# A two-layer sequence model on one core: first-layer steps merged, halved and re-ordered, with a newly searched instruction order

### What is the reference?

```python
# layer 0 attention, twice (global latent, then local window of 32): 16 query heads, 4 key heads of 8
q, k = rope(q, BASE), rope(k, BASE)
q, k = qk_norm(q), qk_norm(k)          # x * rsqrt(mean(x*x) + EPS) over the 8 of a head
x = x + merge_heads(sdpa(q, k, v, mask)) @ wo
x = layernorm(x)
# layer 0 feed-forward: 8 experts, top 2 of a softmax gate, gelu between W1 and W2, + b2
x = layernorm(x + moe(x))
# layer 1 attention: linear and causal, 64 wide, phi(x) = elu(x) + 1
q, k, v = phi(x @ W_q), phi(x @ W_k), x @ W_v
x = layernorm(x + (q @ cumsum(k v^T) / (q . cumsum(k))) @ W_o)
# layer 1 feed-forward ("back"): two blocks of windowed attention (8 heads of 64, window 64)
# and a gated feed-forward of 341 hidden units
```

### Which lines change?

Attention of layer 0: the rotation works on four tiles at a time instead of one, the squares for the query-key norm are taken by ScalarE from the unrotated values, and the low halves of the queries are made in two instructions instead of sixteen. The normalised source is written in two halves, and its transposes, the copy of them and the first products follow by halves. The residual addition ahead of the first norm moves into the local attention. Routing: the counts of tokens for each expert take two products, with a scan on VectorE, and the places are worked out ahead of the biases of the experts. Linear attention: queries and keys are projected together, the values are copied by ScalarE, and the products that don't need the masked scores come first. RUNS and the table of unread products are new (the first run is 227 steps, the last 217; a front has 13 steps fewer).

```diff
 def front_labels():
-        for t in range(NT):
-            add(("rope", a, t), 0, 0.8, 0, 0.8)
+        for t in (0, 4):
+            add(("rope", a, t), 0, 1.7, 0, 1.7)
...
     add(("rk",), 0.8, 1.5)
+    add(("slots",), 0, 5, 0, 5)
+    for t in range(NT):
+        add(("sc", t), 0, 3)
     add(("GT",), 1, 2.5, 1)
     add(("b2",), 2, 3, 0, 1.3)
-    add(("slots",), 0, 4, 0, 4)
-    for t in range(NT):
-        add(("sc", t), 0, 3)
...
 # TensorE, to_t
-                    pe.wait_ge(sg("src"), 5 * b + i + 1)
-                    for t in range(NT):
+                    pe.wait_ge(sg("src"), 10 * b + 2 * i + 1)
+                    for t in range(4):
+                        ins = pe.transpose(place(p, t), src[:, t, :], ident[:, :])
+                    ins.then_inc(sg("half_turned"), 1)
+                    pe.wait_ge(sg("src"), 10 * b + 2 * i + 2)
+                    for t in range(4, NT):
                         ins = pe.transpose(place(p, t), src[:, t, :], ident[:, :])
...
 # TensorE, rk
-                    for t in range(NT):
-                        pe.matmul(p[:, E * NT:E * NT + E], ones_m, both[:, E * t:E * t + E], start=(t == 0), stop=(t == NT - 1))
-                    pe.matmul(p[:, 0:NT * E], tri[:, :], both, start=True, stop=False, skip_group_check=True)
-                    for t in range(NT - 1):
-                        later = p[:, E * (t + 1):E * NT].rearrange("p (t e) -> p t e", e=E)
-                        ins = pe.matmul(later, ones_m, both[:, E * t:E * t + E].unsqueeze(1).to_broadcast([128, NT - 1 - t, E]),
-                                        start=False, stop=(t == NT - 2), skip_group_check=True)
-                    ins.then_inc(filled(b, "rk"), 1)
+                    pe.matmul(p[:, NT * E:2 * NT * E], ones_m, both, start=True, stop=True, skip_group_check=True)
+                    pe.matmul(p[:, 0:NT * E], tri[:, :], both, start=True, stop=True,
+                              skip_group_check=True).then_inc(filled(b, "rk"), 1)
...
 # TensorE, linear attention
-                    yield front_at(b, "lq")
-                    project("lq", 0)
-                    yield front_at(b, "lk")
-                    project("lk", 1)
+                    yield front_at(b, "lqk")
+                    project("lqk", 0, 2)
...
+                    for t in range(NT):
+                        c = 128 * t
+                        pe.matmul(p[:, c + HL:c + HL + 1], lqz[:, c:c + 128], ones[0:HL, :],
+                                  start=(t % 4 == 0), stop=True, skip_group_check=True)
+                    for t in range(1, NT):
+                        c = 128 * t
+                        pe.matmul(p[:, c:c + HL], lqT[:, c:c + 128], lM[:, t, :], start=False, stop=False, skip_group_check=True)
                     pe.wait_ge(sg("l_A"), b + 1)
                     for t in range(NT):
-                        pe.matmul(p[:, 128 * t:128 * t + HL], lA[:, t, :], lkt[:, t, :],
-                                  start=(t % 4 == 0), stop=False, skip_group_check=True)
-                    for t in range(1, NT):
-                        c = 128 * t
-                        pe.matmul(p[:, c:c + HL], lqT[:, c:c + 128], lM[:, t, :], start=False, stop=True, skip_group_check=True)
-                    for t in range(NT):
-                        c = 128 * t
-                        ins = pe.matmul(p[:, c + HL:c + HL + 1], lqz[:, c:c + 128], ones[0:HL, :],
+                        ins = pe.matmul(p[:, 128 * t:128 * t + HL], lA[:, t, :], lkt[:, t, :],
                                         start=False, stop=True, skip_group_check=True)
...
 # ScalarE
-                    p = read(act, b, "toT", i)
-                    act.activation(xT[:, PAD:PAD + S], p, ACT.Copy).then_inc(freed(b, "toT", i), 1)
+                    act.wait_ge(sg("half_turned"), 4 * b + i + 1)
+                    p = slot(b, "toT", i)
+                    act.activation(xT[:, PAD:PAD + 512], p[:, 0:512], ACT.Copy).then_inc(sg("half_xT"), 1)
+                    read(act, b, "toT", i)
+                    act.activation(xT[:, PAD + 512:PAD + S], p[:, 512:S], ACT.Copy).then_inc(freed(b, "toT", i), 1)
...
+                                act.activation(QKsq[:, 4 * i:4 * i + 4, :], p[:, :, 0:160], ACT.Square).then_inc(freed(b, "qkv", a, i), 1)
...
 # VectorE
+                def by_halves(dst, src):
+
+                    for h in range(2):
+                        hs = slice(4 * h, 4 * h + 4)
+                        dve.tensor_tensor(dst[:, hs, :], src[:, hs, :], st_y[:, hs].unsqueeze(2).to_broadcast([128, 4, D]),
+                                          ALU.mult).then_inc(sg("src"), 1)
...
-                    link(dve.tensor_tensor(arena_rope, QR, QR, ALU.mult))
                     yield front_at(b, "qn", a, 1)
-                    link(dve.tensor_reduce(st_a[:, 0:160], arena_rope.rearrange("p t (h d) -> p (t h) d", h=nh), AX, ALU.add))
+                    for i in range(2):
+                        is_free(dve, b, "qkv", a, i)
+                    link(dve.tensor_reduce(st_a[:, 0:160], QKsq.rearrange("p t (h d) -> p (t h) d", h=nh), AX, ALU.add))
...
                     for s in (2, 3):
-                        for t in range(NT):
-                            ins = dve.tensor_tensor(Qs[:, t, :, :, s, :], qv4[:, t], Qs[:, t, :, :, s - 2, :], ALU.subtract)
+                        dve.wait_ge(sg("q_hi"), 4 * b + 2 * a + s - 1)
+                        ins = dve.tensor_tensor(qs4[:, :, :, s, :], qv4, qs4[:, :, :, s - 2, :], ALU.subtract)
...
+                    if a == 1:
+                        yield front_at(b, "S1", 0, 0)
+                        link(dve.tensor_tensor(R[:, :, :], R[:, :, :], XX[b % 2][:, :, :], ALU.add))
...
+                    link(dve.tensor_copy(one_tile, each))
+                    link(dve.tensor_tensor_scan(flat(upto), flat(runs), flat(one_tile), 0.0, ALU.mult, ALU.add))
+                    dve.tensor_tensor(ahead, upto.rearrange("p e t -> p t e"), one_tile.rearrange("p e t -> p t e"), ALU.subtract)
```

More of the change, by code:

```diff
@@ L181, in front_labels @@
     add(("toT", 3), 2, 3, 1.1)
-    for n, p, d, a, v in (("lq", 2, 3, 1, 1.3), ("lk", 2, 3, 1, 2.5), ("lkv", 3.4, 4.5, 0.7, 2.5), ("lv", 2.9, 3, 1, 3),
+    for n, p, d, a, v in (("lqk", 2, 3, 1, 2.5), ("lkv", 3.4, 4.5, 0.7, 2.5), ("lv", 2.9, 3, 1, 3),
                           ("lM", 1.7, 1.8, 0, 3), ("ls", 2, 3.5, 0, 1.3), ("lo", 13, 14, 0, 1.2), ("loT", 1.9, 3.3, 1, 0), ("lwo", 2, 4, 0, 1.3)):
@@ L266 @@
 WARM_TABLE = """
[L267 to L274, removed]
@@ new lines @@
+00d131b210002220303001045090700p040m000000000200110200200000000000000002000020000000000000100001012250000000000000000000000005040008000300003000500010
+114002031000040000020000020000100000025000000225100010010232200020100000a940j0000021900000400300010000300271030000020001010020500000002100020021000000
+00000200201000000000000000000000000000100000001002010000000002000001600100000200004212001500002000001000500100000000006100173hc87130010013013314040110
+1000000002200000000000000000042000400000000106000001000000000020080001000210000000020152200011030500010000000d0201202000000000000004001000000000000000
@@ new lines @@
+00000212000b302371000f31000000091000000002240021010020014020013020000000000000000000000040010005020000000100000310010030000000000000000005003000306100
+095010003000000330150000110130011002000000000000000050000920000420000100000000000010000000101000010000000000000000000100000505000000151000000000000000
+000001220042000001050000040110000010000002692000000a721022610000000001000000000000000030030000030520000012110000110a0300004000004000000100000000000010
+200002000000000000000000000000000000000000002200000000000300000003000030110003000000000000000200000210000100607200032000001010200000000100000002030202
@@ L278 @@
+07c6250c03426000000000500000010000000000000000004000042000000020000202001001030000000000000000000000e0000045200000000000000000500000000000000000000000
+00000000000001010000000000110000000001001000000000002200000
 """
@@ L454, in build @@
         Ks = carve(fa, [128, NT, KV, 4, HD], F16)
+        QKsq = carve(fa, [128, NT, 160])
         fa[1] = 0
@@ L481, in build @@
         ones_m = carve(fa, [128, 128])
+        runs, upto = (part[:, k].rearrange("p t e -> p (t e)").rearrange("p (e t) -> p e t", e=E) for k in range(2))
         fa[1] = 0
-        lqT, lvT, lkT = (carve(fa, [HL, S]) for _ in range(3))
-        lm = [carve(fa, [HL, S]) for _ in range(2)] + [carve(fa, [128, NT * HL])]
-        lone = carve(fa, [HL, S])
+        lqk = carve(fa, [2 * HL, S])
+        lvT, lz, lOT = (carve(fa, [HL, S]) for _ in range(3))
+        lm = [carve(fa, [2 * HL, S]), carve(fa, [128, NT * HL])]
+        lone = carve(fa, [2 * HL, S])[HL:2 * HL, :]
         lkt = carve(fa, [128, NT, HL])
@@ L491, in build @@
         lA = carve(fa, [128, NT, 128])
-        lqz, lz, lOT = lm[0], lm[1], lkT
+        lqT, lkT, lqz = lqk[0:HL, :], lqk[HL:2 * HL, :], lm[0][0:HL, :]
         assert fa[1] <= values_at
```

(119 more changed lines are left out.)

15 lines of the change are left out of this document (3 added, 12 removed), and 16 rows, old and new, of the table RUNS.

### Where does the old version spend its time?

The page is one execution under the profiler, slowest core; times in us unless marked ns, Lnnn a source line. Parts: engine busy times, 40 slices in busy tenths (PEclk is TensorE's granted clock), DMA queues, the critical chain, the costliest instruction groups (busy, mean ns, idle before and its releaser), DMA issues.

```text
span 2404.2 us, 40371 instructions
## 1 busy us (share of the span) xinstructions
PE 1938.3 (81%) x15498; PEld 1187.6 (49%) x15498; DVE 1168.7 (49%) x2324; ACT 1166.9 (49%) x2708; POOL 765.6 (32%) x654
## 2 busy tenths in 40 slices
PE   4885473689996899879989789859988799878886
PEld 2233371445444586534445567524445568545554
DVE  4124103655365534765346543665437543666564
ACT  2642041167853364257854265237774357236462
POOL 1420202065240523155331343026523143135350
PEclk8997596789998899989999899979999899989998
DMA  4000250000000252000000234000000044001010
GB/s 131 1 1 1 96 175 18 0 14 19 6 10 14 84 168 60 7 17 19 6 5 19 70 119 123 5 9 14 14 6 14 6 144 153 15 18 23 14 23 9
DMA packets 52945, 99.23 MB, mean 41 GB/s; under 512 B 11423, under 2 KB 26003, under 8 KB 52627
## 3 DMA queue, kind: packets, MB, share of 16 engines
q1 hardware_dynamic: 47059, 87.74, 12.3%
q0 software_dynamic: 4096, 8.40, 1.2%
q10 hardware_dynamic: 1600, 0.52, 0.1%
HBM read 66.02 MB, written 13.83 MB: 33 GB/s over the span
## 4 chain that ended last, share of the span: by engine, by line
PE 50%; DVE 21%; ACT 10%; POOL 8%; issue 7%; DMA 3%; SPq 1%; ACTq 0%; DVEq 0%; POOLq 0%
PE PB L537 4%; PE PH L778 4%; PE PD L537 4%; PE PB L1167 4%; PE PB L1187 3%; PE PB L1100 3%; PE PD L826 2%; PE PH L1011 2%; ACT front_arena L1298 2%; POOL x_rows L2118 2%; ACT back_arena L1446 2%; PE PD L1000 2%; PE PB L1121 2%; POOL front_arena L2096 2%; PE PB L1223 2%
## 5 line engine op out<-in xcount | busy, mean ns | idle before, releaser
L1298 ACT ACTIVATE front_arena<-PD 128x1024 f32<-128x1024 f32 (+3 forms) x384 | 297.0, 815 | 109.6 <-PE PD L826 107.8
L2156 POOL TENSOR_TENSOR back_arena<-back_arena 128x512 f32<-128x512 f32 x128 | 185.8, 1457 | 513.3 <-DVE back_arena L1961 513.1
L2096 POOL TENSOR_TENSOR front_arena<-front_arena,tri 128x256 f32<-128x256 f32 x256 | 190.9, 760 | 229.4 <-ACT front_arena L1298 228.3
L537 PE MATMUL PB<-ident 128*128 128x512 f16 x823 | 223.3, 392 | 23.1 <-DVE back_arena L1961 13.9
L1446 ACT ACTIVATE back_arena<-PB,fnm 128x128 f32<-128x128 f32 x512 | 181.1, 369 | 104.4 <-DVE fnm L1968 104.2
L1167 PE MATMUL PB<-wqkv,hT 128*128 128x512 f32 x384 | 216.1, 649 | 13.8 <-ACT hT L1416 9.2
L2161 POOL TENSOR_TENSOR fy<-fm,minus_half 128x16 f32<-128x16 f32 x64 | 187.5, 2930 | 77.4 <-DVE fm L1984 75.7
L1968 DVE TENSOR_REDUCE fnm<-PB 128x4 f32<-128x512 f32 x128 | 88.4, 691 | 246.5 <-PE PB L1187 246.2
L537 PE MATMUL PD<-ident 128*128 128x512 f16 x618 | 177.2, 408 | 9.9 <-DVE front_arena L1815 4.1
L778 PE MATMUL PH<-front_arena 128*32 128x512 f32 (+3 forms) x1536 | 164.9, 501 | 19.0 <-POOL front_arena L2096 17.2
L537 PEld LDWEIGHTS PB<-ident 128*128 128x128 f16 x823 | 78.3, 100 | 131.8 <-issue 41.5
(11 more groups left out here) (278 smaller groups left out, 3829.5 us busy)
## 6 DMA issues: line engine op xcount, KB each, us to landing
front_arena<-in_W SPq DMA_DIRECT2D x60, 514.0 KB, 4.9
W<-in_W SPq DMA_DIRECT2D x32, 514.0 KB, 3.6
back_arena<-back_arena SPq DMA_DIRECT2D x128, 128.0 KB, 2.4
y_rows<-front_arena SPq DMA_DIRECT2D x20, 256.0 KB, 5.5
front_arena<-x_rows SPq DMA_DIRECT2D x8, 512.0 KB, 4.2
out_y<-Nb SPq DMA_DIRECT2D x64, 32.0 KB, 1.6
X<-in_L_attn_hidden SPq DMA_DIRECT2D x56, 32.0 KB, 1.9
front_arena<-x_rows SPq DMA_DIRECT2D x4, 448.0 KB, 5.3
```

The lines of the kernel that those rows point to most:

```text
L537: pe.matmul(bank[:, 0:512].rearrange("p (a b) -> p a b", b=128), ident16[:, :], ident16[:, :].unsqueeze(1).to_broadcast([128, 4, 128]), st ...
L1298: act.activation(pb[:, :, 0:n], p[:, :, 0:n], ACT.Exp, scale=INV_SQRT_HD).then_inc(freed(b, "S", half, g, kc, jp), 1)
L2096: pool.tensor_tensor(pb, pb, tri[:, :].unsqueeze(1).to_broadcast([128, 2, 128]), ALU.mult).then_inc(sg("masked"), 1)
L2156: pool.tensor_tensor(T1[k % 2][:, hs, :], T1[k % 2][:, hs, :], T2[:, hs, :], ALU.add).then_inc(sg("rot"), 1)
```

### How fast was the old version?

| | |
|---|---|
| median of three executions | 2406.52 us |
| the profiled execution's own time, its span | 2405.99 us, 2404.2 us |
| mean granted clock of TensorE | 0.916 |
| PE, weight loads, DVE, ACT, POOL busy | 1938.3 (81%), 1187.6, 1168.7 (49%), 1166.9 (49%), 765.6 us |
| of PE: the unread products of line 537 into PB and PD | 223.3 and 177.2 us |
| chain that ended last | PE 50%, DVE 21%, ACT 10%, POOL 8%, issue 7%, DMA 3% |
| last scatter of tokens lands, sequences 0, 1 and 3: starts at | 288.51, 837.45, 1953.07 us |
| first product of the back of sequence 0 on the chain | 461.15 us |

### Did it help?

The edit saved 4.1% of the run time.

The changed kernel takes 2309.47 us (median of four executions, 2309.35 to 2311.86) against 2407.29 us in the same comparison: 0.9587 of the time, 95% interval 0.9547 to 0.9627, 97.8 us less. 2326 us were predicted, with 2286 to 2364 as the range.

What follows compares the result with a forecast made beforehand. It took a chain of handovers through PE, DVE, ACT and POOL as the bound. First front 39 us plus three shared fronts 45 us: 2406 - 84 = 2322 us, with 4 us allowance 2326 us; range 2286 to 2364 us, 8 times in 10.

Steps and rivals of the forecast that it cites:

- Routing, forecast as 13 us: First front's routing: counts become two products, gates and biases move behind the scatter; about 13 us, after 1 us more on VectorE.
- the gate's share of another 4: First front: the gate's first half, with the third transpose and the earlier residual addition, gives 4 us together.
- Linear attention, forecast as 9 us: First front: one projection and two VectorE passes go, late products run before the mask, a fourth transpose is halved; about 9 us.
- The first step that failed: First front's two attentions: square, subtractions, rotation, halved transposes and copies save 6.3 us each, 13 us for both.
- the residual addition's share of the 4 us: First front: the earlier residual addition, with the third transpose and the gate's first half, gives 4 us together.
- the 2.8 forecast: Each attention of the first front: fewer rotation instructions about 1 us, halved transposes and copies some 1.8 us.
- The second step that failed: Three shared fronts beside a back shorten by the same chain, 15 us each or 45 us together; last back stays.
- nothing for the last back: Last back, running alone: it stays as it was, with no gain or loss counted.
- four tenths of what a front loses alone: Shared fronts: only four tenths of the chain's shortening counts, since a back hides part already; 15 us each.
- their 400 us as a sign: PE looks 81% busy, but about 400 us are unread products, so handovers bind more than any engine.
- 4 us of allowance: Added to 2322 us for copies and waits of the halves that don't overlap, giving 2326 us.
- the way to end slower: Worse-fitting order and falling clock cost 15 us a shared sequence, half the first front's gain goes; about 2425 us.

### Why was the prediction right in direction and size, and wrong in two of its terms?

**The main cause.** The 97.8 us come of shorter front steps on a chain of handovers, together with a table of unread products that was cut from 1523 to 1167 to match them. With the new steps alone, in the old alternation of front and back steps and with the old table, the kernel took 2352.5 us. With the new steps and the new alternation but the table of before it took 2355.8 us, with all of the change 2309.5 us, and with new alternation and table on the old steps 2456.4 us. So the steps are worth 55 to 58 us by themselves, and they open another 43 to 46 us that the smaller table takes. The alternation by itself showed no gain: 2352.5 and 2355.8 us differ in it alone. Old alternation with the new table was not run, so it stays open whether the table needs the new alternation.

**That handovers bound the kernel, not an engine, was right.** PE was 81% busy before and is 80% after, with a fifth and then a sixth of that in products nobody reads (400.5 of 1938.3 us, 312.3 of 1853.7 us). Putting one group of steps back in the changed kernel cost 51 us (routing: counts and biases), 41 us (attention: rotation, squares, subtractions) and 28 us (linear attention). They add up to 120 us, more than 98: the alternation and the table of the changed kernel are fitted to the short steps. With routing put back its stage even took up to 71.9 us, where it had been 54.4 us before the change. The halved transposes and the moved residual addition were never put back alone.

**Routing, forecast as 13 us and the gate's share of another 4, was right.** From the first norm's root (GpSimd's short operation in that norm) to the last scatter of the first sequence it is 38.0 instead of 52.8 us, 14.8 us less. 1.8 us of this are from the halved transposes and gate products: from the norm's last multiplication to the end of the gate products it took 8.09 us (237.50 to 245.59) before and 6.27 us (236.88 to 243.15) after. The sixteen small products of the gate at its end take 3.55 us at a granted clock of 0.50, the lower level, after PE had been idle for 4.7 us ahead of the norm's transposes. The Trainium skill (TensorE: Matmul & The Clock Gate, What's actually happening) has the array throttled by default until activity releases it; this row agrees.

**Linear attention, forecast as 9 us, came out at 10.4 us, in part by luck.** It is 45.0 instead of 55.5 us in the first sequence, but the 9 us were a sum over steps alone. With the old table the new steps gave 6.6 to 7.7 us (47.8 and 48.9 us in two kernels), and the table gave the other 2.8 to 3.8 us. The merged and moved steps are 5.2 us of it: with them put back the stage took 50.2 us.

**The first step that failed: 13 us for the two attentions of the first front, and the residual addition's share of the 4 us.** The stage took 226.1 us after and 226.4 us before. In the first of the two attentions the steps did shorten: the query transposes start 27.9 us behind the root of the sequence's first norm (9.07 to 36.98) where it had been 33.1 us (9.41 to 42.55). Of these 5.2 us the square is 1.5, as forecast, and the subtractions with what leads to them 1.8 of 2. Halved transposes and rotation together gave 1.9 us of the 2.8 forecast, as all sixteen products of the projection now stand on the chain, 5.07 us, where eight stood, 2.94 us. Then the rest of the stage gave it back: the new table issues 93 unread products in it instead of 150, and the clock fell. With the old table the same steps took 217.3 us, 9.0 us less than before the change: 7.0 in the first attention, but only 2.1 in the second, where 6.3 had been counted for each. The granted clock over the stage, in the kernel before, the changed one, and the new steps with old alternation and table (same order of steps here):

```profile
9.41:235.76 226.35, 151.62 (x1289) 68.23 (x1289) 72.03 (x204) 102.38 (x127) 51.03 (x71) 0.89 0.10 31
```

```profile
9.07:235.14 226.07, 153.50 (x1232) 70.17 (x1232) 64.67 (x140) 104.81 (x133) 51.28 (x71) 0.83 0.10 31
```

```profile
9.11:226.45 217.34, 155.29 (x1289) 68.58 (x1289) 64.55 (x140) 104.85 (x133) 51.03 (x71) 0.90 0.11 32
```

The columns are the stretch and its length, busy us and instructions of PE, weight loads, DVE, ACT and POOL, then the granted clock, the DMA engines' busy share and GB/s. The clock is 0.89, 0.83 and 0.90, in this order: with 150 unread products TensorE kept its upper level of 2.4 GHz for longer than with 93. One group of products, before and after, shows the price (128 equal products of the local attention, busy us and mean ns of one):

```profile
L873 PE MATMUL PD<-front_arena 128*32 128x128 f32 x128 | 3.9, 274 | 0.0
```

```profile
L880 PE MATMUL PD<-front_arena 128*32 128x128 f32 x128 | 7.0, 410 | 0.7 <-ACT front_arena L1317 0.7
```

The size of this loss varies by some us from one kernel to the next. In the kernel with only the routing put back, the second attention has the same instructions and the same table as in the changed kernel, but it took 67.0 us at a clock of 0.75 instead of 71.4 us at 0.68. The first attention, at 154 to 155 us with the new table and 148 us with the old one, repeats better.

So the whole first front gained 23.6 us (its third norm's root at 421.04 instead of 444.63 us), not 39. With the old table the new steps gained 29.8 us there.

**The second step that failed: 45 us for the three fronts that run beside a back, and nothing for the last back.** From the first front's third norm to the last front's it took 1674.0 us before and 1588.2 us after: 85.8 us less, 29 us for each. The last back, alone, took 298.3 us instead of 285.6, 12.7 us more, of which the forecast had nothing; with the table of before it took 290.0 us. That is 73 us net instead of 45. The forecast took four tenths of what a front loses alone, and for the steps by themselves that was not too little: in the old alternation and with the old table the three fronts gave 23.5 us together, 8 us each. With the new alternation and the old table they gave 35.6 us, 12 us each. The table added the other 50 us (1638.4 to 1588.2 us) and cost 8 us each in the first front and the last back. (The profiled execution with the old table was 12.5 us under that kernel's median, so these 34 us net are fewer than the 46 us between the medians.) Unread products, which fill a wait, became the wait themselves once the steps around them were shorter: they were 190 us of the chain before the change, 244 us with the new steps, the new alternation and the old table, and 168 us with the new table. The forecast had counted their 400 us as a sign that PE is not the limit and their removal as a risk, and had not asked what cutting them is worth. Once the table fits, a step is not hidden beside a back: with the attention's steps put back in the changed kernel, its attentions took 8.6 to 12.3 us more beside a back and only 4.4 us more with none.

**That 2326 us came so close to 2309.5 us is partly luck.** The two misses, 15 us too much in the first front and 28 us too little behind it, partly cancel. The 13 us that are left and 4 us of allowance are what 2326 us stood above the measured time.

**Of the way to end slower, one part came true.** It had the clock fall more often in the shared stretches, but between the third norms the granted clock is 0.94 before and after. It fell in the quiet ones: from 0.89 to 0.83 in the first front's attentions, from 0.83 to 0.69 in its linear attention and from 0.95 to 0.93 in the last back. The other parts were half of the first front's gain gone, of which 15 of 39 us came true, and a new order that fits worse, which the old steps saw (46 us slower) and the new steps did not. The sum given for it was also off: 2406 us, plus 45 us for the shared stretches, less the 19.5 us that the first front would still gain, is about 2431 us, not 2425.

**A smaller loss that was not foreseen.** The experts' stage is 0.5 to 2.5 us longer in each sequence, 7 us in sum. In the first sequence 1.5 of its 2.2 us went away with the routing put back, which also takes the biases out of this stage. In the others the cause was not isolated.

### What carries over to other kernels?

In a kernel that is bound by handovers, read each stage by itself in a stretch with nothing beside it, and forecast the shared stretches twice: with the order and the filler as they are, and with both fitted anew. Here the new steps by themselves gave 8 us a front in the shared stretches, and 29 us once alternation and table were fitted to them. Where products that nobody reads hold up TensorE's clock, count them on the chain: when a step beside them gets shorter, their number has to be fitted again. That was worth 46 us here, beside 58 us for the steps themselves. And an order and a table fitted to a set of steps belong to them: on the old steps the same pair cost 46 us.

### What was not expected of the hardware?

- Fewer unread products can cost and gain in the same run, and the faster kernel had the lower clock. In the first front's two attentions, 93 instead of 150 let the clock fall from 0.90 to 0.83 and cost 9 us. In its linear attention the clock fell to 0.69 from 0.86, and the stage still got 2.8 us shorter, 45.0 instead of 47.8 us (the changed kernel beside new steps in the old alternation and with the old table). Over the whole run the clock was 0.903 to 0.908 at 2309.5 us, and 0.915 to 0.926 at 2355.8 us with the old table alone put back.
- Merged VectorE instructions gain by their number. The 16 subtractions of 128 elements took 289 ns each and, overlapping, 3.33 us from start to end. Two of 1024 elements take 1.22 us each and 2.28 us from start to end, 2048 elements a partition either way. The Trainium skill (VectorE: DVE Perf Modes, The TRN2 errata — SBUF-src ops pay a fixed extra latency per instruction) says that many small tiles pay such a term for each one, a large tile once; these rows agree.
- Executions of one kernel spread very differently: 2309.35 to 2311.86 us for the changed kernel (four of them), 2343.29 to 2356.83 us with the old table in it (five), 2397.64 to 2428.44 us for the kernel before (eighteen). In the kernel before the slowest of these executions had a granted clock of 0.905 and the fastest 0.922. Why the changed kernel hardly spreads was not looked into.
